# A transformer layer with routed experts: packing and clearing later in body 18, and shorter lags for the first list's tiles

## The chip, the cores and the metric

The kernel runs on one core of a Trainium2 chip. TensorE multiplies matrices, VectorE reduces and adds, ScalarE applies functions, GpSimd does small arithmetic and issues indirect transfers, and SyncE issues the other transfers. The metric is the time of one execution in microseconds of device time, the median over several executions. The program is written without automatic scheduling: every engine has its own list of instructions, and they wait for each other by semaphores.

## The reference

The input is 16 batches of 256 rows with 128 values. Per batch: causal attention with 16 heads of 8, a projection, residual and two layer norms. Then each of the 4096 rows is routed to the best two of 14 experts, each a two-layer network (128 to 256 to 128) with a Gelu between, and the two answers are added with softmax weights, clipped and normalised again:

```python
x = layernorm(x + attention(x, w_qkv, w_proj, b_proj, ln_gamma, ln_beta))
top2_p, top2_i = top_k(softmax(x @ gate_w.T), 2)
w = top2_p / top2_p.sum(-1)
all_out = gelu(x @ w1[e] + b1[e]) @ w2[e] + b2[e]      # for the two experts e of each row
x = layernorm(x + clip(x + w[0] * out0 + w[1] * out1, -100, 100))
```

## The kernel before

**Attention as a pipeline of bodies.** Every engine runs the same bodies t = 0 to 21, each with eight slots u = 0 to 7 (`NP` = 8, `B` = 16 batches). In body t, batch t is loaded and projected, batch t - 3 has its scores and exponentials (`scores` on TensorE, L890 on ScalarE, one unit per slot, eight units per batch), batch t - 4 its values, heads and projection, batch t - 5 its layer norms, its gate and its two best experts, and batch t - 6 gets numbers for its rows, which GpSimd then writes with four indirect scatters to `sorted_rows` in memory, sorted by expert (L803; `scatters` at L539 says in which slot each of the four stands). Bodies 18 to 21 are the end of this pipeline: scores end early in body 19, the last batch (15) has its norm in body 20 and is numbered in body 21.

**The experts' work as two lists of tiles.** A tile is 128 sorted rows of one expert. There are 77 places for them: a first list of K1 = 30 tiles, which can be made from the first 11 batches, and a second one of 47. The first list is written by VectorE in `first_list`, at the end of body 17; TensorE transposes it (`turn_list`, L1634) at the front of body 18, and VectorE packs it into words (`pack`, L1176) that SyncE and VectorE read as register values. In the same place `clear_pad` (L1132) clears a buffer of padding rows, which SyncE and GpSimd write to memory much later (L658, L830).

**Steps of a tile and their lags.** A function `layers` (TensorE L1601, ScalarE L869, VectorE L1093) and `send` (GpSimd L752) are called with a step s, and each does in step s what is due for tiles with smaller numbers. For tile n:

- VectorE copies the expert's weights into one of six buffers in step n (L1100), and the rows' numbers in step n + 1 (L1105).
- TensorE transposes the rows in step n (L1606), ScalarE copies them in step n (L874).
- TensorE runs the hidden layer (L1617) and ScalarE the Gelu (L880) in step n + 2.
- TensorE runs the second layer (L1624) in step n + 4.
- VectorE adds the bias (L1109) and GpSimd scatters the result rows to `results` (L757) in step n + 5.

`first_steps` (L425) spreads the first list's steps over the last bodies: steps 0 to 5 in slots 2 to 7 of body FIRST = 19, then one step a slot in bodies 20 and 21, up to step 21. Steps 22 to 34 follow behind the bodies, and then `run_tiles` runs the second list. The calls stand at the end of a slot on TensorE, ScalarE and GpSimd, and at written-out places in VectorE's body (`steps(t, u)`).

**Orders that matter here.** In body 18 VectorE's list is: pack, clear the padding, statistics of y (L1263, L1283), read of the ranks (L1287), yg (L1305), row numbers (L1270), ys (L1316), its statistics (L1324, L1329), reciprocals of the heads' sums and the heads (L1247, L1253). TensorE's values of quad 2 (L1571, slot 2) wait until VectorE has read the ranks (`rank_read`), since both use one bank of the accumulator memory. In body 19 TensorE's slot 3 has the values of quad 3, slots 4 and 5 turn the heads (L1579), slot 6 transposes x2 (L1752, which waits for ScalarE's L934 and through it for GpSimd's constants L764 to L769) and the heads (L1757), slot 7 has the gate (L1658) and the projection. VectorE's top-8 (L1351) needs the gate. GpSimd's list has, per body, the first norm's constants (L793, L795) in slot 0, the second norm's (L764 to L769) in slot 4, four scatters of sorted rows and, in the last three bodies, one result scatter a slot. The result buffers form a ring of `YR` = 10, and SyncE reads `results` back only when all 77 scatters have landed (L670 to L672).

Of the kernel before, what the change touches and what calls it, by code (L numbers as in the profile page):

```python
# [13 lines left out]
P = 128  # L14
# [12 lines left out]
def transformer_layer(nc, x, w_qkv, w_proj, b_proj, ln_gamma, ln_beta, gate_w, w1, b1, w2, b2, out):  # L27
# [64 lines left out]
    with ExitStack() as ctx:  # L92
# [342 lines left out]

        def early_tile(step):

            def is_tile(n):
                return 0 <= n < K1

            def at(s):
                step(s, s % XR, s // XR, is_tile)

            return at
# [6 lines left out]
        def run_tiles(eng, body):  # L451

            def is_tile(n):
                return K1 <= n < TILES

            for s in range(K1, TILES + 5):
                body(s, s % XR, s // XR, is_tile)
# [247 lines left out]
        def _(pool):  # L705
# [126 lines left out]
            for s in range(AFTER, K1 + 5):  # L832
                early_tile(send)(s)
# [30 lines left out]
        def _(act):  # L864
# [4 lines left out]
            def layers(s, q, turn, is_tile):  # L869
                if is_tile(s):  # L870
                    act.wait_ge(rows_turned, s + 1)

                    after(act, h_ready, FC * (s - HR + 1))
                    act.copy(rows_t[:, s % HR], turned(s)).then_inc(rows_copied, 1)  # L874
                if is_tile(s - 2):

                    after(act, layer2_done, s - 2 - HR + 1)
                    for f in range(FC):
                        act.wait_ge(h_ready, FC * (s - 2) + (f + 1 if s - 2 >= K1 else FC))
                        act.activation(hT[:, (s - 2) % HR, f], hidden_of(s - 2, f), ACT.Gelu,  # L880
                                       bias=expert_now[(s - 2) % XR][:, AT_B1 + f:AT_B1 + f + 1]).then_inc(gelu_done, 1)
# [91 lines left out]
            for s in range(AFTER, K1 + 5):  # L973
                early_tile(layers)(s)
# [36 lines left out]
        def _(dve):  # L1011
# [81 lines left out]
            def layers(s, q, turn, is_tile):  # L1093
# [13 lines left out]
                if is_tile(s - 5):  # L1107
                    dve.wait_ge(layer2_done, s - 4)
                    dve.tensor_tensor(y_rows[:, (s - 5) % YR, 0:D], second(s - 5), expert_now[(s - 5) % XR][:, AT_B2:AT_W2],  # L1109
                                      ALU.add).then_inc(y_biased, 1)  # L1110
# [91 lines left out]
            def body(t, r, lap):  # L1202
# [71 lines left out]
                if t == B + 2:  # L1274
                    pack(M[1], K1, 0, 0, 1)
                    clear_pad()
# [30 lines left out]
                if on(t - 6) and t < B + 5:  # L1307
                    number_rows()
                steps(t, 2)
# [100 lines left out]
            for s in range(AFTER + 1, K1 + 5):  # L1410
                early_tile(layers)(s)
# [81 lines left out]
        def _(pe):  # L1493
# [107 lines left out]
            def layers(s, q, turn, is_tile):  # L1601
# [5 lines left out]
                if is_tile(s - 2):  # L1607
                    pe.wait_ge(rows_copied, s - 1)
                    pe.wait_ge(expert_ready, s - 1)

                    after(pe, gelu_done, FC * (s - 3))
                    if s - 2 == K1:

                        pe.wait_ge(gelu_done, FC * K1)
                        pe.wait_ge(y_biased, K1)
                    for f in range(FC):
                        pe.matmul(hidden_of(s - 2, f), expert_now[(s - 2) % XR][:, f * P:f * P + P], rows_t[:, (s - 2) % HR],  # L1617
                                  start=True, stop=True).then_inc(h_ready, 1)
                if is_tile(s - 4):
                    pe.wait_ge(gelu_done, FC * (s - 3))  # L1620

                    after(pe, y_biased, s - 5)
                    for f in range(FC):
                        last = pe.matmul(second(s - 4), hT[:, (s - 4) % HR, f],  # L1624
                                         expert_now[(s - 4) % XR][:, AT_W2 + f * D:AT_W2 + f * D + D],
                                         start=(f == 0), stop=(f == FC - 1))
# [10 lines left out]
            def body(t, r, lap):  # L1637
                for u in range(NP):
                    m, i = m_unit(t, u)
# [124 lines left out]
                    for s in first_steps(t, u):  # L1764
                        early_tile(layers)(s)
# [12 lines left out]
            for s in range(AFTER + 1, K1 + 5):  # L1778
# [69 lines left out]
```

## Time and profile before

| | us |
|---|---|
| median of 3 runs | 435.67 (434.43 to 438.76) |
| the profiled execution | 436.51, of which 434.8 are the span of its instructions |
| mean granted TensorE clock in it | 0.923 of full speed |

All times below are microseconds from the start of the span unless marked ns. A line of the timeline says: start, duration, engine, line of the kernel, operation, output and input by the program's names, how many instructions were merged, and in square brackets how long the engine had been idle just before and what ended that. PE is TensorE, DVE is VectorE, ACT is ScalarE, POOL is GpSimd, SP is SyncE. Names cover buffers that share memory: q_stack and k_stack also hold the experts' weights, flat the padding.

### The profile page before, as it was taken

What the parts mean: (1) busy time and instruction counts of PE and PEld (TensorE: products, weight loads), DVE (VectorE), ACT (ScalarE), POOL (GpSimd) and SP (SyncE); (2) the same over time, 40 slices, a digit from 0 to 9 for tenths busy, and PEclk for the clock granted to TensorE, in tenths of its full rate; (3) what the DMA queues carried; (4) which work ended last, traced back from release to release, by engine and by line L of the source; (5) the groups of instructions that cost most, each with busy time, mean ns of one, the idle gap of its engine ahead of it and who ended that gap; (6) DMA issues with size and microseconds to landing.
All of it is one profiled execution on the core that took longest, in us unless ns stands there. A gap on an engine that the chain in (4) does not pass through costs nothing. (4 is left out here: it accounts for less than half of the span.)

```text
span 434.8 us, 12845 instructions
## 1 busy us (share of the span) xinstructions
PE 350.4 (81%) x4145; PEld 257.7 (59%) x4145; DVE 320.5 (74%) x1056; ACT 263.7 (61%) x624; POOL 290.4 (67%) x455
## 2 busy tenths in 40 slices
PE   5558899899889988998988878759768999993950
PEld 4335556566556655665555535648658989881950
DVE  6766588888888888888888854675844999950695
ACT  2115667777777877777677747636537777660154
POOL 6512255788877887797776634787777777774380
PEclk9558999999999999999999967997988999998895
DMA  5422234444444444444331141132343333311853
GB/s 127 114 75 64 77 91 104 122 124 114 113 119 120 111 116 115 122 115 124 97 95 56 40 76 33 50 86 68 93 153 100 102 100 98 98 54 37 263 165 117
DMA packets 72974, 44.02 MB, mean 101 GB/s; under 512 B 13233, under 2 KB 68931, under 8 KB 72796
## 3 DMA queue, kind: packets, MB, share of 16 engines
q1 hardware_dynamic: 66650, 33.11, 28.8%
q0 software_dynamic: 4640, 9.36, 6.6%
q10 hardware_dynamic: 1618, 0.73, 0.7%
q8 instruction: 34, 0.56, 0.6%
q14 instruction: 32, 0.26, 0.2%
HBM read 18.54 MB, written 12.36 MB: 71 GB/s over the span
## 5 line engine op out<-in xcount | busy, mean ns | idle before, releaser
L890 ACT ACTIVATE probs<-S 128x768 f32<-128x768 f32 x128 | 103.6, 809 | 37.6 <-PE S L1517 32.4
L757 POOL DMA_INDIRECT results<-tile_rows x77 | 78.2, 1016 | 24.9 <-issue 18.1
L1238 DVE TENSOR_REDUCE row_max<-S 128x4 f32<-128x1024 f32 x64 | 78.0, 1218 | 17.8 <-PE S L1552 17.4
L803 POOL DMA_INDIRECT sorted_rows<-x,row_no x64 | 65.5, 1024 | 32.6 <-DVE row_no L1270 18.6
L1571 PE MATMUL O<-probs,flat 128*32 128x256 f32 (+1 forms) x1024 | 57.5, 344 | 2.2 <-DVE row_chosen L1287 2.2
L1509 PE MATMUL S<-q_stack,k_stack 64*128 64x256 bf16 (+1 forms) x512 | 44.2, 251 | 8.0 <-ACT probs L890 6.3
L776 POOL TENSOR_SCALAR_AFFINE_SELECT probs<-probs 128x256 f32<-128x256 f32 x104 | 39.3, 404 | 10.0 <-ACT probs L890 9.7
L1238 DVE TENSOR_REDUCE row_max<-M 128x8 f32<-128x1024 f32 (+1 forms) x32 | 39.0, 1219 | 9.4 <-PE M L1552 9.4
L1571 PEld LDWEIGHTS O<-probs,flat 128*32 128x32 f32 x1024 | 27.5, 112 | 24.6 <-issue 6.8
L810 POOL TENSOR_TENSOR flat<-rest,flat 128x512 bf16<-128x512 f32 x16 | 18.6, 1164 | 32.7 <-ACT flat L910 23.1
L1546 PE MATMUL S<-k_stack,q_stack 64*128 64x256 bf16 (+1 forms) x320 | 26.6, 263 | 7.6 <-DVE row_max L1238 6.0
L1509 PEld LDWEIGHTS S<-q_stack,k_stack 64*128 64x128 bf16 x512 | 17.4, 95 | 25.1 <-ACT probs L890 15.0
L880 ACT ACTIVATE hT<-S,k_stack 128x128 f32<-128x128 f32 x76 | 23.7, 363 | 10.9 <-PE S L1617 10.5
L880 ACT ACTIVATE hT<-S,q_stack 128x128 f32<-128x128 f32 x78 | 24.4, 365 | 4.0 <-PE S L1617 3.6
L1100 DVE COPY q_stack<-experts 128x642 f32 x39 | 22.6, 581 | 5.7 <-DVE tile_rows L1109 4.3
L1100 DVE COPY k_stack<-experts 128x642 f32 x38 | 22.6, 596 | 4.1 <-DVE tile_rows L1109 3.2
L1617 PE MATMUL S<-rows_t,k_stack 128*128 128x128 f32 x152 | 25.0, 291 | 0.0
L1624 PE MATMUL M<-k_stack,hT 128*128 128x128 f32 x132 | 22.8, 298 | 2.5 <-DVE tile_rows L1109 2.1
L934 ACT ACTIVATE x<-ys,centre,rstd 128x128 f32<-128x128 f32 x32 | 14.0, 486 | 17.4 <-POOL centre L769 17.4
L1617 PE MATMUL S<-rows_t,q_stack 128*128 128x128 f32 x156 | 24.0, 277 | 0.0
L1624 PE MATMUL M<-q_stack,hT 128*128 128x128 f32 x116 | 20.0, 296 | 4.7 <-DVE tile_rows L1109 4.2
L1546 PEld LDWEIGHTS S<-k_stack,q_stack 64*128 64x128 bf16 x320 | 11.2, 97 | 18.0 <-issue 9.4
(271 smaller groups left out, 886.1 us busy)
## 6 DMA issues: line engine op xcount, KB each, us to landing
q_stack<-flat SPq DMA_DIRECT2D x96, 64.0 KB
k_stack<-flat SPq DMA_DIRECT2D x85, 64.0 KB
tile_rows<-sorted_rows SPq DMA_DIRECT2D x77, 64.5 KB
experts<-in_L_ffn_w_dram SPq DMA_DIRECT2D x28, 128.0 KB
xin<-in_L_attn_target_dram SPq DMA_DIRECT2D x16, 128.0 KB, 3.1
xres<-in_L_attn_target_dram SPq DMA_DIRECT2D x16, 128.0 KB
out_dram<-probs SPq DMA_DIRECT2D x8, 256.0 KB, 2.3
q_stack<-results SPq DMA_DIRECT2D x7, 256.0 KB, 3.1
```

Source lines behind the costliest of these rows:

```text
L757: pool.indirect_dma_start(results, bass.IndirectOffsetOnAxis(ap=y_rows[:, slot, D:ROW].bitcast(U32), axis=0), y_rows[:, slot, 0:D], None, ...
L776: last = pool.affine_select(out=diag, in_=diag, compare_op=ALU.is_ge, fill=0.0, base=0, pattern=[[0, 2], [1, P]], channel_multiplier=-1)
L803: pool.indirect_dma_start(sorted_rows, bass.IndirectOffsetOnAxis(ap=row_no[:, q * 2 * TT + n:q * 2 * TT + n + 1], axis=0), x2[:, q, n % 2, ...
L880: act.activation(hT[:, (s - 2) % HR, f], hidden_of(s - 2, f), ACT.Gelu, bias=expert_now[(s - 2) % XR][:, AT_B1 + f:AT_B1 + f + 1]).then_in ...
L890: act.activation(probs[:, n].rearrange("p (a q) -> p a q", a=2), S[0][:, :].rearrange("p (a q) -> p a q", a=2)[:, :, 0:T + P], ACT.Exp, sc ...
L1100: dve.tensor_copy(expert_now[q], experts[:, bass.ds(e * SIZE, SIZE)]).then_inc(expert_ready, 1)
L1238: dve.tensor_reduce(row_max[:, s % R, :, g0:g0 + ng, half], maxima_of[i][:, :].rearrange("p (a h k) -> p a h k", a=2, h=ng), X, ALU.max).t ...
L1509: last = pe.matmul(S[0][:, 512 * a + at:512 * a + at + nq], k_stack[rows, b, n, half * P:half * P + P], q_stack[rows, b, n, T - nq:T], sta ...
L1546: pe.matmul(to[:, 512 * a + j * keys:512 * a + j * keys + keys], q_stack[rows, b, g0 + j, half * P:half * P + P], k_stack[rows, b, g0 + j, ...
L1571: last = pe.matmul(O[32 * j:32 * j + 32, T - nq:T], v_flat[:, at:at + 32], probs[:, h // 2, (h % 2) * (T + P) + of:(h % 2) * (T + P) + of ...
L1617: pe.matmul(hidden_of(s - 2, f), expert_now[(s - 2) % XR][:, f * P:f * P + P], rows_t[:, (s - 2) % HR], start=True, stop=True).then_inc(h_ ...
L1624: last = pe.matmul(second(s - 4), hT[:, (s - 4) % HR, f], expert_now[(s - 4) % XR][:, AT_W2 + f * D:AT_W2 + f * D + D], start=(f == 0), st ...
```

## The change

1. On VectorE, in body 18, `pack` moves from the front of the body to behind the row numbers, and `clear_pad` to behind the statistics of ys.
2. The lags become a table. The second list keeps (2, 4, 5, 5) for hidden layer and Gelu, second layer, bias, scatter; the first list gets (1, 2, 3, 3). Its loops behind the bodies end at K1 + 3 instead of K1 + 5.
3. On TensorE the first list's steps move from the end of a slot to its front (step 0 stays at the end of slot 2 of body 19, behind its waits).
4. The later places of the four scatters of sorted rows (slots 3 to 6 instead of 2 to 5) hold from body 19 on instead of body 20.

```diff
+        FIRST_LAGS, LAGS = (1, 2, 3, 3), (2, 4, 5, 5)
+        def lags(is_tile):
+            return FIRST_LAGS if is_tile(0) else LAGS
...
-            return {3: (0,), 4: (1,), 5: (2,), 6: (3,)}.get(u, ()) if t >= B + 4 else {2: (0,), 3: (1,), 4: (2,), 5: (3,)}.get(u, ())
+            return {3: (0,), 4: (1,), 5: (2,), 6: (3,)}.get(u, ()) if t >= B + 3 else {2: (0,), 3: (1,), 4: (2,), 5: (3,)}.get(u, ())
...
             def send(s, q, turn, is_tile):
-                if is_tile(s - 5):
-                    slot = (s - 5) % YR
-                    pool.wait_ge(y_biased, s - 4)
+                n = s - lags(is_tile)[3]
+                if is_tile(n):
+                    slot = n % YR
+                    pool.wait_ge(y_biased, n + 1)
...
-            for s in range(AFTER, K1 + 5):
+            for s in range(AFTER, K1 + FIRST_LAGS[-1]):
...
-                if is_tile(s - 2):
-                    after(act, layer2_done, s - 2 - HR + 1)
+                n = s - lags(is_tile)[0]
+                if is_tile(n):
+                    after(act, layer2_done, n - HR + 1)
...
                 q = (t - 6) % 2
-                if t == B + 2:
-                    pack(M[1], K1, 0, 0, 1)
-                    clear_pad()
...
                     number_rows()
+                if t == B + 2:
+                    pack(M[1], K1, 0, 0, 1)
                 steps(t, 2)
...
                         dve.bn_aggr(moments2[:, i], stats2[:, i]).then_inc(stats2_done, 1)
+                if t == B + 2:
+                    clear_pad()
                 steps(t, 3)
...
             def body(t, r, lap):
                 for u in range(NP):
+                    for s in first_steps(t, u) if (t, u) != (FIRST, 2) else ():
+                        early_tile(layers)(s)
                     m, i = m_unit(t, u)
...
                         pe.wait_ge(exp_done, NP * B)
-                    for s in first_steps(t, u):
-                        early_tile(layers)(s)
+                        early_tile(layers)(0)
```

TensorE's `layers` and VectorE's take their lags from the same table in the same way.

## Rows read from the trace of the kernel before

**Rows 1.** The page: busy time of each engine over the whole span.
```profile
PE 350.4 (81%) x4145; PEld 257.7 (59%) x4145; DVE 320.5 (74%) x1056; ACT 263.7 (61%) x624; POOL 290.4 (67%) x455
```

**Rows 2.** Timeline of POOL, from the first result scatter to the last.
```profile
282.20 1.01 POOL L757 DMA_INDIRECT results<-tile_rows  x1 [2.00 <-DVE tile_rows L1109]
...
291.62 0.25 POOL L764 TENSOR_SCALAR var_eps<-moments 128x2 f32<-128x2 f32 x1
...
318.48 0.95 POOL L830 DMA_INDIRECT sorted_rows<-flat,pad_at  x1 [0.30 <-issue]
...
397.20 0.97 POOL L757 DMA_INDIRECT results<-tile_rows  x1 [0.30 <-issue]
```

**Rows 3.** POOL grouped by line, 282 to 398.2: busy us, mean ns, idle before.
```profile
L757 POOL DMA_INDIRECT results<-tile_rows x77 | 78.2, 1016 | 24.9 <-issue 18.1 <-DVE tile_rows L1109 6.8
```

**Rows 4.** Timeline of DVE, body 18.
```profile
251.87 0.18 DVE L1181 TENSOR_TENSOR expert_part<-M,expert_unit 1x30 f32<-1x30 f32 x1 [2.18 <-PE M L1634]
...
253.12 1.78 DVE L1137 MEMSET flat<- 128x2064 f32 x1 [0.41 <-issue]
...
255.69 0.18 DVE L1287 TENSOR_TENSOR row_chosen<-chosen,O 128x56 f32<-128x56 f32 x1
...
260.81 0.26 DVE L1247 RECIPROCAL inv_sum<-G 128x16 f32<-128x16 f32 x1 [2.15 <-PE G L1579]
```

**Rows 5.** Timeline of PE, body 18: the ranks' last matmul and the values.
```profile
252.70 0.17 PE L1695 MATMUL O<-both,earlier 128*128 128x28 bf16 x1
...
255.92 1.51 PE L1571 MATMUL O<-probs,flat 128*32 128x256 f32 x16 [1.89 <-DVE row_chosen L1287]
```

**Rows 6.** Timeline of ACT: softmax units of batch 15, the first two and the last.
```profile
254.07 0.81 ACT L890 ACTIVATE probs<-S 128x768 f32<-128x768 f32 x1 [0.55 <-PE S L1517]
258.12 0.81 ACT L890 ACTIVATE probs<-S 128x768 f32<-128x768 f32 x1 [3.24 <-PE S L1517]
...
269.55 0.81 ACT L890 ACTIVATE probs<-S 128x768 f32<-128x768 f32 x1 [0.55 <-PE S L1517]
```

**Rows 7.** Timeline of SP: the first row loads of the first list.
```profile
257.72 3.61 SPq L648 DMA_DIRECT2D tile_rows<-sorted_rows  x6
```

**Rows 8.** One stretch: span, us, PE PEld DVE ACT POOL busy, PEclk, DMA, GB/s.
```profile
256.00:257.00 1.00, 1.00 (x14) 0.52 (x16) 0.62 (x3) 0.00 (x0) 0.92 (x2) 0.50 0.70 13
```

**Rows 9.** Timeline of PE, body 19.
```profile
271.06 0.86 PE L1571 MATMUL O<-probs,flat 128*32 128x256 f32 x16
272.17 0.30 PE L1606 MATMUL S<-ident,tile_rows 128*128 128x128 f32 x1 [0.26 <-ACT rows_t L874]
272.40 0.44 PE L1579 MATMUL G<-ident,heads_t 128*128 128x128 f32 x2
...
277.82 0.61 PE L1617 MATMUL S<-rows_t,q_stack 128*128 128x128 f32 x4
...
278.72 0.52 PE L1658 MATMUL M<-gate_t,x2T 128*128 128x14 f32 x4
```

**Rows 10.** Timeline of ACT, body 19.
```profile
270.38 1.28 ACT L968 ACT_TABLE_LOAD   x1
...
271.98 0.37 ACT L924 COPY heads_t<-O 128x256 f32<-128x256 f32 x1
272.51 0.27 ACT L874 COPY rows_t<-S 128x128 f32<-128x128 f32 x1 [0.15 <-PE S L1606]
...
278.47 0.62 ACT L880 ACTIVATE hT<-S,q_stack 128x128 f32<-128x128 f32 x2
```

**Rows 11.** Timeline of DVE, bodies 19 and 20, and the second list's first bias.
```profile
273.10 0.50 DVE L1100 COPY q_stack<-experts 128x642 f32 x1
...
279.27 0.26 DVE L1351 MAX8 top_v_all<-M 128x8 f32<-128x14 f32 x2 [3.00 <-PE M L1658]
...
281.12 0.28 DVE L1109 TENSOR_TENSOR tile_rows<-S,q_stack 128x128 f32<-128x128 f32 x1
...
335.16 0.29 DVE L1109 TENSOR_TENSOR tile_rows<-M,q_stack 128x128 f32<-128x128 f32 x1 [0.74 <-PE M L1624]
```

More of the change, by code:

```diff
@@ L454, in is_tile @@
                 return K1 <= n < TILES
-            for s in range(K1, TILES + 5):
+            for s in range(K1, TILES + LAGS[-1]):
                 body(s, s % XR, s // XR, is_tile)
@@ L972, in _ @@
             run(act, body)
-            for s in range(AFTER, K1 + 5):
+            for s in range(AFTER, K1 + FIRST_LAGS[-1]):
                 early_tile(layers)(s)
@@ L1106, in layers @@
                                     rows[:, (s - 1) % XR, D:ROW].bitcast(U32)).then_inc(ids_copied, 1)
-                if is_tile(s - 5):
-                    dve.wait_ge(layer2_done, s - 4)
-                    dve.tensor_tensor(y_rows[:, (s - 5) % YR, 0:D], second(s - 5), expert_now[(s - 5) % XR][:, AT_B2:AT_W2],
+                n = s - lags(is_tile)[2]
+                if is_tile(n):
+                    dve.wait_ge(layer2_done, n + 1)
+                    dve.tensor_tensor(y_rows[:, n % YR, 0:D], second(n), expert_now[n % XR][:, AT_B2:AT_W2],
                                       ALU.add).then_inc(y_biased, 1)
@@ L1409, in _ @@
             pack(G, LISTED, WORDS1, BLOCKS1, 2)
-            for s in range(AFTER + 1, K1 + 5):
+            for s in range(AFTER + 1, K1 + FIRST_LAGS[-1]):
                 early_tile(layers)(s)
@@ L1606, in layers @@
                     pe.transpose(turned(s), rows[:, q, 0:D], ident[:, :]).then_inc(rows_turned, 1)
[L1607 to L1612, printed above, removed]
+                n = s - lags(is_tile)[0]
+                if is_tile(n):
+                    pe.wait_ge(rows_copied, n + 1)
+                    pe.wait_ge(expert_ready, n + 1)
+                    after(pe, gelu_done, FC * (n - 1))
+                    if n == K1:
                         pe.wait_ge(gelu_done, FC * K1)
@@ L1616, in layers @@
                     for f in range(FC):
-                        pe.matmul(hidden_of(s - 2, f), expert_now[(s - 2) % XR][:, f * P:f * P + P], rows_t[:, (s - 2) % HR],
+                        pe.matmul(hidden_of(n, f), expert_now[n % XR][:, f * P:f * P + P], rows_t[:, n % HR],
                                   start=True, stop=True).then_inc(h_ready, 1)
-                if is_tile(s - 4):
-                    pe.wait_ge(gelu_done, FC * (s - 3))
-                    after(pe, y_biased, s - 5)
+                n = s - lags(is_tile)[1]
+                if is_tile(n):
+                    pe.wait_ge(gelu_done, FC * (n + 1))
+                    after(pe, y_biased, n - 1)
                     for f in range(FC):
-                        last = pe.matmul(second(s - 4), hT[:, (s - 4) % HR, f],
-                                         expert_now[(s - 4) % XR][:, AT_W2 + f * D:AT_W2 + f * D + D],
+                        last = pe.matmul(second(n), hT[:, n % HR, f],
+                                         expert_now[n % XR][:, AT_W2 + f * D:AT_W2 + f * D + D],
                                          start=(f == 0), stop=(f == FC - 1))
@@ L1777, in _ @@
             turn_list(G, 2)
-            for s in range(AFTER + 1, K1 + 5):
+            for s in range(AFTER + 1, K1 + FIRST_LAGS[-1]):
                 early_tile(layers)(s)
```

6 lines of the change are left out of this document (3 added, 3 removed).

## The prediction, made before the changed kernel was run

> **What bounds the kernel now.** I read the page's busy shares first, and they mislead: TensorE has 81% of the span and GpSimd only 67% [rows 1]. The timeline of GpSimd says more. From its first result scatter at 282.20 us, before which it still sat idle for 2.00, to the last, which ends at 398.17, it never rests [rows 2]. The grouped view of this stretch shows it in one line: 77 scatters of a mean 1.016 us, with 24.9 us of idle time before them in all. Take off the first 2.00 and each has 0.30 us, the fixed gap between two indirect transfers [rows 3]. So a scatter costs GpSimd about 1.28 us, and 116 us of the kernel are one full queue. SyncE reads the results back only when all scatters have landed, so the remaining 36.6 us of the span (434.8 - 398.2) hang on that. Hence the test for every edit here is: by how much does it move the moment from which GpSimd's queue is full, and does it make a hole in the queue afterwards? Work that becomes faster on TensorE, VectorE or ScalarE while GpSimd has a backlog is worth nothing.
>
> The run up to 282 is bound otherwise. In body 18 VectorE waits 2.18 us for the transposed list, packs it and clears 1.78 us of padding, all in front of the tables that TensorE needs [rows 4]. TensorE has the ranks ready by 252.87 but its value matmuls stand 1.89 us until VectorE reads them at 255.69 [rows 4, 5]. ScalarE's softmax units show what that costs: the unit at 254.07 ended its usual 0.55 wait plus 0.81 work, the next started 4.05 us later [rows 6]. I take the period without a stall as 0.81 + 0.55 = 1.36.
>
> **Packing and clearing further down (body 18).** VectorE can read the ranks at about 252.92 instead of 255.69, so the next softmax unit starts at 254.07 + 1.36 = 255.43 instead of 258.12: 2.69 us. The pack (from 251.87 to 0.41 before 253.12, 0.84 us, [rows 4]) then lies between the row numbers and the normalisation and still leaves that some 2.5 us earlier than now. SyncE gets its words some 1.9 us later; its first row load stands at 257.72 and TensorE's first transposes come 13 us later, so that is covered [rows 7, 9]; were it not, it would cost those 1.9. The clear (1.78, 0.07, and 0.41 of waits, 2.26 us) falls into the 2.15 us that VectorE idles before 260.81 [rows 4]; but the heads come sooner too, so about 1.2 us of it now lie ahead of them and 0.95 on TensorE's path. I count that in the next step.
>
> There is a second gain. TensorE's granted clock stands at 0.50, its lower level of 1.2 GHz, just behind the stall [rows 8]; a value matmul group takes 1.51 us there [rows 5] and 0.86 when the full clock is back [rows 9]. Laid out with full-clock durations and the late clear, the seven units from 258.12 to 269.55 [rows 6] start at 255.43, 256.80, 258.15 (1.36 apart, the values under the exponentials), 260.55 (heads late by 0.95, then 0.44 and values 0.86 on the path), 261.95, 264.0 (projection and values on the path) and 265.4: 4.15 us earlier, not 2.69. The bounds are 2.7 (the clock falls all the same) and 4.15; I take 4.15, as the stall stands in the rows in front of the fall. The Trainium skill (TensorE: Matmul & The Clock Gate, section on what is actually happening) says that the throttled state is the default and that activity releases it. This agrees with those rows; by it 4.15 is the likelier end, and the same rule speaks against the next part, which puts waits on TensorE.
>
> **TensorE's steps at the front, lags 1, 2, 3 (bodies 19 and 20).** Now the tiles stand ahead of the attention work in TensorE's queue, and each step waits on ScalarE. I follow it in the times of the old trace, before the 4.15 are taken off. ScalarE loads the Gelu table at 270.38 for 1.28 us [rows 10]; the second transpose can only run at 272.17 [rows 9]. Today the value matmuls of 271.06 lie under that load. With the change they come after step 1: transpose and hidden layer until 272.9, values until 273.65 (+1.75). Then, on ScalarE, head copy 0.37, row copy 0.27, two Gelus 0.62 [rows 10], each begun just before the one ahead ends, until 274.8; TensorE's second layer of tile 0 (0.61, as the hidden layer's row [rows 9]) ends at 275.4, and only then come the heads that are turned at 272.40 today: +3.0. VectorE's reciprocal and product (0.55) and the expert's copy (0.50, [rows 11]) reach 276.95; hidden layer, second layer, turned heads again: 277.9 (+3.7). One more such round (heads 0.55, copy 0.50, two layers) puts the transposes of x2 at 280.45, ScalarE's copies and a Gelu hold step 5 until 282.4, and the gate matmuls of 278.72 [rows 9] start at 282.9: +4.2. VectorE's top-8 goes from 279.27 [rows 11] to about 283.45, and everything of VectorE in body 20 is 4.2 later in these times. So body 19 gives back what body 18 gained.
>
> GpSimd meanwhile: the bias of tile 0 ends at 281.40 today and its scatter starts 0.80 later [rows 2, 11]. With the shorter lags the biases of tiles 0, 1 and 2 end at 279.8, 280.85 and 285.6. With scatters of body 19 a slot later, only one stands ahead of the normalisation's constants instead of two; that brings these about 1 us forward, to a ScalarE that is then still held by the ring above: nothing. By 289 to 290 GpSimd has done four result scatters and batch 15's first constants, in the old order as in the new: the earlier start fills the old 2.00 idle, and the later gate opens a new hole of the same size.
>
> Then VectorE is short of tiles. The biases of tiles 4 to 6 end at 290.3, 291.7 and 293.95, GpSimd waits for the first two (0.8 of latency each), and reaches the constants of batch 15 at 296.2. Today that is 291.62 [rows 2], with two scatters fewer done, or 294.2 like for like: 2.0 lost. Behind the gate of body 20 tile 10 is late by another 0.6 (2.3 at half clock, as TensorE stands some 3 us before it), and in body 21 tile 12, behind the ranks of the last batch, by 1.6. From there GpSimd has the last scatters of x2 to do and a backlog again. Sum: 2.0 + 0.6 + 1.6 = 4.2 us of new holes. Bounds: 2.8 if no latency is paid at a hole, 5.6 with the half clock in body 20. I take 4.2.
>
> **Two steps fewer, pad scatter.** The loops end two steps sooner, but TensorE, ScalarE and VectorE are ahead of GpSimd's queue there: nothing. The pad scatter, at 318.48 today, now has 19 result scatters of the first list ahead of it and 11 behind instead of 13: 1.25 + 11 x 1.28 = 15.3 us of queued work. The second list's first bias came 17.0 us after it (335.16 + 0.29 - 318.48) [rows 2, 11], but two table loads and the first list's end held it; I estimate 12. Cost 0, at worst 1.7.
>
> **Sum.** -4.15 + 4.2 = +0.05 us on the profiled execution's 436.51 us (span 434.8 and 1.7 around it), which is 0.84 above the median of the runs, 435.67. On the median: 435.7 us. With its terms at their bounds the likeliest case runs from -1.4 (-4.15 + 2.8) to +2.9 (-2.7 + 5.6): 434.3 to 438.6.
>
> **Rivals.** (1) The ring on TensorE is shorter than I drew it, and the shorter lags do what they can: the first scatter goes out early enough to fill the 2.00 us before 282.20 and no new hole opens. Then -4.15 - 2.0 = -6.15: 429.5 us. For it: GpSimd is the bound and every microsecond by which its queue fills earlier counts in full. Against it: each link of the ring is a row above, and TensorE takes its queue in order. (2) TensorE falls to half clock in body 19, because it now waits several times on ScalarE and VectorE. Of the ring from 272 to 283 some 7.1 us are TensorE's own work (five transposes with hidden layers of 0.72, values 0.86, four second layers of 0.45 net, two turned heads of 0.44 [rows 9]); at 1.51 / 0.86 they take 5.4 more, GpSimd has no backlog to cover it, and the time is 441.1 us, slower. It decides as soon as the granted clock of that stretch is 0.5. For it: the clock fell in body 18 behind gaps of this kind. Against it: it stayed at 1.00 in the old body 19. (3) The moves do nothing at all, because the old stall is only replaced by another wait of the same length: 435.7 us, inside the forecast.
>
> **How the numbers follow.** Likeliest case, with rival 3: 0.50. Rival 1: 0.28. Rival 2: 0.22. A measurement of this kernel can tell about 1% (4.4 us) from no change. Rival 1 lies 1.4% below and rival 2 1.2% above, so faster 0.28, same 0.50, slower 0.22. The range runs from 429.0 to 441.0: down past rival 1's time, up to about rival 2's.
>
> **What would show it.** Right: in body 18 no wait of the value matmuls for the ranks, full clock, and the last softmax unit near 265.4; in body 19 the value matmuls behind a hidden layer, turned heads three microseconds later against the softmax than now, and the top-8 near 279 in spite of the gain; holes of GpSimd before result scatters in bodies 20 and 21 with VectorE's bias as releaser; last scatter within 3 us of 398. Wrong: GpSimd without holes from 276 on (rival 1), a granted clock of 0.5 in body 19 (rival 2), or a hole before the second list's first scatter, which would mean that the pad scatter's place matters.

## The result, and the profile after

| | before | after |
|---|---|---|
| median of 10 runs each, us | 435.82 (434.43 to 438.76) | 441.75 (437.93 to 446.87) |
| ratio of the times, 95% interval | | 1.0118 (1.0079 to 1.0158) |
| the profiled execution, us | 436.51 | 445.67, of which 443.9 are the span |

The changed kernel is slower by 1.2%. Neither the forecast (435.7) nor the first rival (429.5) came about; the time is near the second rival's (441.1): on the forecast's base of 435.67 the ratio makes 440.8, at the upper end of the stated range. The ratio is one of means and leaves out executions over 1.5% above the fastest of their kernel, among them one of the ten of after (446.87) and the profiled one, whose mean granted clock is 0.899; so what is said below of body 19 is read in a second kernel as well, *front_in_19*, which has the same code in that body. The profiled pair differs by 9.2 us and the ratio stands for 5.1: the usual execution loses less than this trace shows.

GpSimd's timeline shows the loss (columns as ahead of the prediction; all line numbers are some 8 to 15 further down than before):

```profile
278.45 1.01 POOL L765 DMA_INDIRECT results<-tile_rows  x1 [5.79 <-DVE tile_rows L1119]
...
287.04 0.98 POOL L765 DMA_INDIRECT results<-tile_rows  x1 [4.37 <-DVE tile_rows L1119]
...
309.22 1.00 POOL L765 DMA_INDIRECT results<-tile_rows  x1 [2.62 <-DVE tile_rows L1119]
...
314.81 1.14 POOL L765 DMA_INDIRECT results<-tile_rows  x1 [3.23 <-DVE tile_rows L1119]
...
406.05 0.97 POOL L765 DMA_INDIRECT results<-tile_rows  x1 [0.30 <-issue]
```

The queue that was full without a break from 282.20 [rows 2, 3] starts 3.75 us earlier now and has holes (idle stretches of GpSimd) in front of result scatters, where VectorE's bias is late. With two more (1.31 and 1.52) the five holes behind the first scatter are 13.05 us; less the usual gap of 0.30 each that is 11.55. Start and holes together make 11.55 - 3.75 = 7.8 of the 8.85 us by which the last scatter is later in this execution (406.05 against 397.20).

Body 18 did what was forecast. ScalarE's softmax units of batch 15, where [rows 6] had the stall:

```profile
252.42 0.81 ACT L899 ACTIVATE probs<-S 128x768 f32<-128x768 f32 x1 [0.55 <-PE S L1528]
253.77 0.81 ACT L899 ACTIVATE probs<-S 128x768 f32<-128x768 f32 x1 [0.55 <-PE S L1528]
...
258.92 0.81 ACT L899 ACTIVATE probs<-S 128x768 f32<-128x768 f32 x1 [0.86 <-PE S L1528]
...
263.90 0.81 ACT L899 ACTIVATE probs<-S 128x768 f32<-128x768 f32 x1 [0.55 <-PE S L1528]
```

From the first to the last of these it is 11.48 us, and 15.48 in [rows 6]: 4.0 gained. The stretch from 256 to 257 now has a granted clock of 1.00 instead of the 0.50 of [rows 8].

Body 19 on TensorE, as [rows 9] before:

```profile
266.52 0.45 PE L1617 MATMUL S<-ident,tile_rows 128*128 128x128 f32 x1 [1.05 <-ACT rows_t L882]
...
267.76 1.51 PE L1582 MATMUL O<-probs,flat 128*32 128x256 f32 x16
...
271.99 0.64 PE L1590 MATMUL G<-ident,heads_t 128*128 128x128 f32 x2
...
273.82 1.19 PE L1629 MATMUL S<-rows_t,q_stack 128*128 128x128 f32 x4 [0.99 <-ACT rows_t L882]
...
275.66 0.64 PE L1590 MATMUL G<-ident,heads_t 128*128 128x128 f32 x2
...
283.09 0.87 PE L1673 MATMUL M<-gate_t,x2T 128*128 128x14 f32 x4
```

The values take 1.51 us here, the price of the lower clock in [rows 5], not the 0.86 of [rows 9]; the hidden layer takes 1.19, not 0.61. The stretch by windows (us, then busy time of PE, PEld, DVE, ACT and POOL, the granted clock, DMA share, GB/s):

```profile
268.00:281.00 13.00, 9.67 (x51) 7.68 (x43) 3.04 (x13) 4.54 (x16) 6.29 (x10) 0.50 0.14 37
```

The same stretch of front_in_19:

```profile
268.00:281.00 13.00, 10.27 (x55) 8.42 (x55) 4.07 (x18) 3.60 (x12) 6.06 (x10) 0.50 0.13 35
```

The row of after shows both things at once: TensorE works 9.67 of 13 us at its lower level of 1.2 GHz, and VectorE only 3.04, because it waits for TensorE. VectorE's rows show why one late engine makes the other late:

```profile
272.66 0.26 DVE L1257 RECIPROCAL inv_sum<-G 128x16 f32<-128x16 f32 x1 [4.65 <-PE G L1590]
272.95 0.29 DVE L1263 TENSOR_TENSOR heads<-G,inv_sum 128x128 f32<-128x128 f32 x1
273.22 0.50 DVE L1109 COPY q_stack<-experts 128x642 f32 x1
...
284.00 0.26 DVE L1362 MAX8 top_v_all<-M 128x8 f32<-128x14 f32 x2 [5.68 <-PE M L1673]
```

TensorE's hidden layer at 273.82 waits for the row copy and for the expert's weights. The profile names ScalarE's row copy, but that copy had ended at 273.14; VectorE's weight copy (the one of 273.22 above) ended at 273.72.

```profile
272.87 0.27 ACT L882 COPY rows_t<-S 128x128 f32<-128x128 f32 x1
```

So the ring is: turned heads (TensorE), reciprocal and heads (VectorE), weight copy behind them (VectorE), hidden and second layer (TensorE), turned heads again. One turn takes 275.66 - 271.99 = 3.67 us.

From the start of the last softmax unit to the gate it was 9.17 us [rows 6, 9], the forecast had 13.35, and after has 19.19.

### The profile page after: what moved, and what is told of

It reads as the page before. It is cut to its first block and busy times, and to the rows that moved or that the text cites. A ratio compares the mean times of both kernels' runs of the same rounds, so it can differ in the third digit from the quotient of the medians.

```text
span 443.9 us, 12845 instructions
## 1 busy us (share of the span) xinstructions
PE 358.0 (81%) x4145; PEld 266.1 (60%) x4145; DVE 319.7 (72%) x1056; ACT 263.5 (59%) x624; POOL 289.1 (65%) x455
## 5 line engine op out<-in xcount | busy, mean ns | idle before, releaser
L765 POOL DMA_INDIRECT results<-tile_rows x77 | 77.1, 1002 | 40.2 <-DVE tile_rows L1119 20.7
L1582 PE MATMUL O<-probs,flat 128*32 128x256 f32 (+1 forms) x1024 | 55.5, 335 | 0.3 <-DVE row_chosen L1294 0.3
L1629 PE MATMUL S<-rows_t,q_stack 128*128 128x128 f32 x156 | 29.0, 317 | 3.6 <-ACT rows_t L882 1.8
L1629 PE MATMUL S<-rows_t,k_stack 128*128 128x128 f32 x152 | 26.7, 304 | 4.8 <-ACT rows_t L882 3.7
L1629 PEld LDWEIGHTS S<-rows_t,q_stack 128*128 128x128 f32 x156 | 24.7, 226 | 5.0 <-issue 2.7
L1629 PEld LDWEIGHTS S<-rows_t,k_stack 128*128 128x128 f32 x152 | 22.8, 215 | 6.5 <-ACT rows_t L882 4.7
```

The source lines that it names most:

```text
L1582: last = pe.matmul(O[32 * j:32 * j + 32, T - nq:T], v_flat[:, at:at + 32], probs[:, h // 2, (h % 2) * (T + P) + of:(h % 2) * (T + P) + of ...
L1629: pe.matmul(hidden_of(n, f), expert_now[n % XR][:, f * P:f * P + P], rows_t[:, n % HR], start=True, stop=True).then_inc(h_ready, 1)
```

## The experiments

The table gathers all of them, with a ratio to the runs of before on the same chip; the columns behind it are from each kernel's profiled execution. The median is of four executions for lags_front_only, steps_at_end, end_old_scatters and filled_19, of six for end_dve_ahead, of eight for filled_lean and of ten for the others. "Gate" is the time from the start of the last softmax unit to the gate matmuls of batch 14 in body 19.

| kernel | median, us | ratio (95% interval) | profiled, us | first and last result scatter | gate |
|---|---|---|---|---|---|
| before | 435.82 | | 436.51 | 282.20, 397.20 | 9.17 |
| after | 441.75 | 1.0118 (1.0079 to 1.0158) | 445.67 | 278.45, 406.05 | 19.19 |
| pack_clear_only | 433.61 | 0.9932 (0.9902 to 0.9963) | 437.03 | 278.81, 397.29 | 10.02 |
| lags_front_only | 444.49 | 1.0160 (1.0091 to 1.0230) | 444.65 | 279.18, 405.70 | 15.69 |
| steps_at_end | 430.58 | 0.9848 (0.9805 to 0.9891) | 431.43 | 274.72, 391.85 | 7.96 |
| old_lags_front | 440.20 | 1.0091 (1.0062 to 1.0120) | 438.14 | 278.48, 398.53 | 10.55 |
| front_in_19 | 439.01 | 1.0023 (0.9983 to 1.0063) | 438.31 | 279.55, 399.04 | 18.19 |
| front_from_20 | 435.41 | 0.9972 (0.9944 to 1.0000) | 436.22 | 273.63, 396.52 | 7.96 |
| end_old_scatters | 429.64 | 0.9824 (0.9775 to 0.9872) | 429.65 | 274.31, 389.97 | 8.68 |
| filled_19 | 442.11 | 1.0118 (1.0071 to 1.0165) | 442.02 | 277.86, 402.34 | 16.52 |
| dve_ahead | 439.60 | 1.0055 (1.0012 to 1.0098) | 436.94 | 273.00, 396.79 | 11.08 |
| filled_lean | 439.87 | 1.0085 (1.0050 to 1.0120) | 439.37 | 274.88, 399.62 | 14.26 |
| lags_at_end | 432.93 | 0.9920 (0.9889 to 0.9951) | 433.38 | 278.03, 393.72 | 8.69 |
| end_dve_ahead | 429.29 | 0.9824 (0.9797 to 0.9851) | 429.65 | 274.06, 390.02 | 8.53 |

**The change in its parts.** First the parts of the change were taken singly: packing and clearing on the kernel before; the changed kernel without them; the changed kernel with TensorE's steps back at the slot's end; and the changed kernel with the old lags.

*pack_clear_only*: the kernel before, with

```diff
-                if t == B + 2:
-                    pack(M[1], K1, 0, 0, 1)
-                    clear_pad()
...
+                if t == B + 2:
+                    pack(M[1], K1, 0, 0, 1)
                 steps(t, 2)
...
+                if t == B + 2:
+                    clear_pad()
                 steps(t, 3)
```

> Only the packing and clearing move; lags, TensorE's steps and the scatters stay as before. Theory A (the loss of the change is made in TensorE's queue in body 19, and body 18 gains on its own): the value matmuls of body 18 wait no more for the ranks, the last softmax unit starts about 4 us earlier against body 18's first one, GpSimd's first result scatter comes 4 us earlier and the queue behind it stays full: about 431.7 us, 4 below before. Theory B (GpSimd's queue takes the gain away whatever comes first): 435 to 437 us.

It is faster by 0.7%, 3.0 us (1.6 to 4.3 by the interval), between the two theories. The first scatter comes 3.4 us earlier, but in the profiled execution the queue does not stay full: ahead of the second list's first scatter there is a hole that the kernel before has not. First VectorE's wait in the kernel before, then in this one, then this one's TensorE, VectorE and GpSimd at the start of the second list:

```profile
324.10 0.15 DVE L1105 COPY tile_rows<-tile_rows 128x1 uint32<-128x1 uint32 x1 [3.07 <-DMA results<-tile_rows]
```
```profile
322.59 0.15 DVE L1105 COPY tile_rows<-tile_rows 128x1 uint32<-128x1 uint32 x1 [4.81 <-DMA results<-tile_rows]
```
```profile
331.14 1.17 PE L1618 MATMUL S<-rows_t,q_stack 128*128 128x128 f32 x4
335.06 0.29 DVE L1109 TENSOR_TENSOR tile_rows<-M,q_stack 128x128 f32<-128x128 f32 x1 [1.20 <-PE M L1625]
336.12 1.09 POOL L757 DMA_INDIRECT results<-tile_rows  x1 [2.94 <-DVE tile_rows L1109]
```

VectorE's copy of row numbers waits for a result buffer to come free in both kernels, but longer here (4.81 us), and ends only 1.5 us earlier than in before. Then TensorE's first three hidden layers of the second list run at half clock (1.06 to 1.17 each, 0.61 to 0.68 in before), which takes most of the rest: the second list's first bias comes at 335.06, as in before (335.16, [rows 11]), and GpSimd, whose queue is ahead by then, stands. In this execution nothing of the earlier start is left at the last scatter (397.29 against 397.20). But it is the longest of the ten (437.03, 3.4 above their median), and there is no trace of a usual one. The wait and the clock were read from this trace and not tried by themselves.

*lags_front_only*: the changed kernel, without part 1:

```diff
-                if t == B + 2:
-                    pack(M[1], K1, 0, 0, 1)
                 steps(t, 2)
...
+                if t == B + 2:
+                    pack(M[1], K1, 0, 0, 1)
+                    clear_pad()
                 if on(t - 5):
                     measure_y()
```

> All of the change but the packing and clearing, which stay at the front of body 18. Theory A: the gain of body 18 is gone and the loss stays: about 445 us, 4 above the changed kernel. Theory B (the moved packing itself costs something in bodies 19 to 21, as the clear lies in front of the heads): no slower than the changed kernel, 438 to 441 us.

The parts 2 to 4 alone cost 1.6%, as theory A has it. Its holes are like those of after (4.12, 1.64, 1.54, 3.23 and 1.52 behind the first scatter). Its TensorE has the list of after in body 19, but in the profiled execution the full clock held until 278, so it shows the ring at full clock:

```profile
274.06 0.38 PE L1589 MATMUL G<-ident,heads_t 128*128 128x128 f32 x2
...
276.64 0.38 PE L1589 MATMUL G<-ident,heads_t 128*128 128x128 f32 x2
...
278.22 1.07 PE L1628 MATMUL S<-rows_t,k_stack 128*128 128x128 f32 x4 [1.09 <-issue]
```

One turn takes 2.58 us, against 3.67 at half clock in after. The idles of about 1 us ahead of the hidden layers are there at full clock too.

*steps_at_end*: the changed kernel, with

```diff
                 for u in range(NP):
-                    for s in first_steps(t, u) if (t, u) != (FIRST, 2) else ():
-                        early_tile(layers)(s)
...
-                        early_tile(layers)(0)
+                    for s in first_steps(t, u):
+                        early_tile(layers)(s)
```

> The changed kernel with TensorE's steps back at the end of their slots; the lags of 1, 2, 3, 3 stay. Theory A (the place at the front is what puts ScalarE's and VectorE's waits ahead of the attention work): the value matmuls of quad 3 lie under the table load again, the gate of body 19 comes about 3 to 4 us earlier, no half clock in body 19: 430 to 434 us. Theory C (the short lags alone make the ring, wherever the steps stand): 438 to 442 us, with holes of GpSimd in bodies 19 to 21 as in the changed kernel.

It is 1.5% faster than before, within theory A's range, so one of the four parts turns the sign of the whole. From 274.72 to 391.85 GpSimd never waits more than 0.30:

```profile
391.85 0.97 POOL L765 DMA_INDIRECT results<-tile_rows  x1 [0.30 <-issue]
```

and body 19 on TensorE is at full clock:

```profile
268.94 0.38 PE L1590 MATMUL G<-ident,heads_t 128*128 128x128 f32 x2
...
269.86 0.68 PE L1629 MATMUL S<-rows_t,q_stack 128*128 128x128 f32 x4 [0.43 <-DVE q_stack L1109]
...
270.82 0.38 PE L1590 MATMUL G<-ident,heads_t 128*128 128x128 f32 x2
...
273.63 0.52 PE L1671 MATMUL M<-gate_t,x2T 128*128 128x14 f32 x4
```

The turned heads follow each other in 1.88 us instead of 3.67. By the 2.58 of lags_front_only, 1.09 of this is the clock. The other 0.70 is the order: the heads stand ahead of the layers, and VectorE works on heads and weights while TensorE runs a layer, instead of the two taking turns.

*old_lags_front*: the changed kernel, with

```diff
-        FIRST_LAGS, LAGS = (1, 2, 3, 3), (2, 4, 5, 5)
+        FIRST_LAGS, LAGS = (2, 4, 5, 5), (2, 4, 5, 5)
```

> The changed kernel with the old lags 2, 4, 5, 5 for the first list as well; TensorE's steps stay at the front of the slots. If the place alone costs (theory A in its strong form): 437 to 442 us. If place and short lags cost only together (a step at the front waits for a Gelu or a copied expert of the slot just before): only the first transposes wait, some 1 to 2 us in body 19, and body 18's gain is kept: 431 to 435 us.

With the steps at the front the short lags are worth nothing that can be told (1.0091 against 1.0118, the intervals overlap). Against pack_clear_only the front costs 1.0091 - 0.9932 = 1.6% here (6.9 us), with the old lags and without a half clock in body 19: the ring there is short (gate after 10.55, granted clock 1.00 from 268 to 281). But of the next five second layers three stand 1.1 to 1.2 us behind biases that VectorE has later in its list and one 0.6 behind a Gelu, and GpSimd has holes of 1.70 and 2.68 at 299 and 304.

**In which bodies the front costs.** *front_in_19* has the front in body 19 alone, *front_from_20* in bodies 20 and 21 alone:

```diff
-                    for s in first_steps(t, u) if (t, u) != (FIRST, 2) else ():
+                    for s in first_steps(t, u) if t == FIRST and u != 2 else ():
```
```diff
-                    for s in first_steps(t, u) if (t, u) != (FIRST, 2) else ():
+                    for s in first_steps(t, u) if t > FIRST else ():
```

(each with the other bodies' steps at the slot's end).

> The changed kernel with TensorE's steps at the slot's front in body 19 alone; in bodies 20 and 21 they stand at the slot's end. Theory A: the ring of body 19 (gate 284 to 289 where the steps at the end have it at 273.6) is the loss, and bodies 20 and 21 add little: 438 to 442 us, first hole of GpSimd 4 to 6 us and the holes behind 300 us gone or under 2 us in sum. Rival B: the front costs as much in bodies 20 and 21: 434 to 436.

> The changed kernel with TensorE's steps at the slot's end in body 19 and at its front in bodies 20 and 21. Theory A: 430.5 to 433 us, first result scatter at 275 to 276 us and no hole over 1.5 us before the second list. Rival B: 434 to 438, with holes of 4 us in sum behind 290 us.

Both theories were half right. Against steps_at_end, body 19's front costs 1.0023 - 0.9848 = 1.75% (7.6 us) and that of bodies 20 and 21 another 1.24% (5.4 us); together 13.0, and after stands 2.70% (11.8 us) above steps_at_end. So the two losses add up within their intervals, and I had thought too little of the second. In front_in_19 GpSimd stands 5.68 ahead of its first scatter, one hole of 3.02 follows, and no more from there; in front_from_20 the early holes are gone, and 2.59 and 3.23 stand at 299 and 305 (two smaller ones, 0.86 and 1.52, come later).

The hole of 3.23 can be followed in the rows of after, body 21, first TensorE's, then VectorE's:

```profile
310.34 1.06 PE L1629 MATMUL S<-rows_t,q_stack 128*128 128x128 f32 x4
311.19 1.06 PE L1637 MATMUL M<-q_stack,hT 128*128 128x128 f32 x4
```

```profile
308.83 0.28 DVE L1119 TENSOR_TENSOR tile_rows<-M,k_stack 128x128 f32<-128x128 f32 x1
...
312.40 0.21 DVE L1294 TENSOR_TENSOR row_chosen<-chosen,O 128x56 f32<-128x56 f32 x1 [3.29 <-PE O L1710]
...
313.75 0.28 DVE L1119 TENSOR_TENSOR tile_rows<-S,q_stack 128x128 f32<-128x128 f32 x1
```

VectorE waits 3.29 us for the ranks, which now stand on TensorE behind two tiles' layers, and the next bias, hence the next scatter (314.81), stands behind that wait in VectorE's list. With the steps at the end the same wait is 0.44:

```profile
297.49 0.21 DVE L1294 TENSOR_TENSOR row_chosen<-chosen,O 128x56 f32<-128x56 f32 x1 [0.44 <-PE O L1708]
```

The layers ahead of these ranks ran at half clock (1.06 each) in every profiled kernel with short lags and the front in body 21, and just ahead of the ranks at full clock (0.61) in steps_at_end. How much of the second loss is the order and how much the clock was not tried.

**Clock or ring.** Two kernels keep TensorE busy where it waits in body 19, with multiplications that nobody reads, ahead of every wait (*filled_19*) or, but for one place, only in the waits (*filled_lean*). From filled_lean, where `filled` stands for steps 1, 3, 4 and 5 of the first list:

```diff
+            def fill(count):
+                for _ in range(count):
+                    pe.matmul(O[:, 256:256 + P], ident[:, :], ident[:, :], start=False, stop=False, skip_group_check=True)
...
+                    if filled and s > 1:
+                        fill(3)
                     pe.wait_ge(rows_copied, n + 1)
```

> The changed kernel, steps at the front, with added multiplications of the identity by itself on TensorE ahead of its waits in steps 1, 3, 4 and 5 (three ahead of the transposes, three ahead of the first layer, two ahead of the second; nobody reads what they add to spare columns). Theory A: half the clock in body 19 is what the front costs beyond the forecast; with the engine kept busy the granted clock from 268 to 281 us is 0.9 to 1.0, the first hole shrinks by 3 to 6 us and the time is 436 to 439. Rival B: the waits alone set it: clock up but 441 or more. If the clock stays at 0.5 the run decides nothing and the added work makes it 442 to 447.

filled_19 has the full clock and no gain (442.11), which is what rival B said. But its fillers stand in the ring themselves: with eight of them a step, turned heads follow each other in 3.31 us, where the same order at full clock takes 2.58 without them. So what the clock gives may be hidden by what the fillers take, and the next run puts them into the waits.

> The changed kernel, with added multiplications of the identity by itself on TensorE only where it waits in body 19: three ahead of the transposes of step 1 and three ahead of the hidden layers of steps 3, 4 and 5 (nobody reads what they add to spare columns). Theory A: with the granted clock kept at 0.9 to 1.0 from 268 to 281 us and no filler in the way, turned heads follow each other in 2.2 to 2.6 us instead of 3.67, the gate starts 3 to 5 us earlier and the time is 436 to 439. Rival B: the clock is up but GpSimd's holes behind 285 us stay and the time is 441 or more.

Its stretch from 268 to 281:

```profile
268.00:281.00 13.00, 9.31 (x75) 8.61 (x76) 5.40 (x26) 6.44 (x23) 7.54 (x10) 1.00 0.17 47
```
```profile
271.38 0.68 PE L1638 MATMUL S<-rows_t,q_stack 128*128 128x128 f32 x4 [0.45 <-ACT rows_t L882]
...
277.97 0.52 PE L1682 MATMUL M<-gate_t,x2T 128*128 128x14 f32 x4
```

The gate comes 14.26 us after the last softmax unit, against 18.19 in front_in_19 and 19.19 in after, whose code in this body is the same but for the fillers. So the half clock is 3.9 to 4.9 us of the way to the gate. The time fell between the two expectations (439.87). Of those 3.9 to 4.9 us the ratios show only 0.33% (1.4 us), and the intervals of filled_lean and after overlap: the holes behind 281 (2.35, 1.64, 1.73, 3.23) remain, and a hidden layer at 282.85 is at half clock again (1.19). With the full clock in body 19 the kernel is still 0.85% slower than before, so most of the loss is not the half clock of this body.

*dve_ahead*: the changed kernel with VectorE's steps 2 and 3 ahead of its heads, which takes the weight copy out of the ring:

```diff
                 steps(t, 3)
+                if t == FIRST:
+                    steps(t, 4)
                 if on(t - 4):
                     invert_sums(0)
...
-                steps(t, 4)
+                steps(t, 5 if t == FIRST else 4)
...
-                steps(t, 5)
+                if t > FIRST:
+                    steps(t, 5)
```

> The changed kernel, with VectorE's steps 2 and 3 (slots 4 and 5 of body 19) moved ahead of its reciprocals and heads of the same slot, so that the experts' weights are copied before VectorE waits for the turned heads. Theory A: the front closes a ring in which each hidden layer waits for a weight copy (0.50) behind the heads (0.55) behind TensorE's turned heads; without it TensorE's two idles of 0.99 us before the hidden layers go, the first result scatter comes 2 to 6 us earlier and the time is 434 to 439 us. Rival B: the ring is ScalarE's, or the half clock falls for other reasons: idles and granted clock stay and the time is 440 to 443.

```profile
268.00:281.00 13.00, 9.12 (x75) 8.26 (x75) 6.54 (x32) 7.64 (x29) 10.60 (x15) 1.00 0.24 61
```
```profile
269.48 0.38 PE L1593 MATMUL G<-ident,heads_t 128*128 128x128 f32 x2
269.70 0.27 PE L1620 MATMUL S<-ident,tile_rows 128*128 128x128 f32 x1
269.81 0.61 PE L1632 MATMUL S<-rows_t,q_stack 128*128 128x128 f32 x4
270.25 0.61 PE L1640 MATMUL M<-q_stack,hT 128*128 128x128 f32 x4
270.70 0.38 PE L1593 MATMUL G<-ident,heads_t 128*128 128x128 f32 x2
```

In the trace theory A holds fully: the idles of 0.99 are gone, the turned heads follow each other in 1.22 us (2.58 at full clock with the copy in the ring), and the first scatter goes out at 273.00 with no wait for a bias. This also shows that the releaser which the profile named for the hidden layer was the wrong one. The median, 439.60, is just outside A's range; the profiled execution took 436.94. Of the ten executions four took 435.0 to 436.9 at mean granted clocks of 0.927 to 0.932, and six 439.1 to 440.6 at 0.917 to 0.922. What differed in the six is not in a trace here. Behind body 19 the holes of bodies 20 and 21 are there as in front_from_20 (2.43 and 3.23).

**The lags and the scatters.** *lags_at_end* is the kernel before with the short lags alone. *end_old_scatters* is steps_at_end with the scatters of sorted rows where they were:

```diff
-            return {3: (0,), 4: (1,), 5: (2,), 6: (3,)}.get(u, ()) if t >= B + 3 else {2: (0,), 3: (1,), 4: (2,), 5: (3,)}.get(u, ())
+            return {3: (0,), 4: (1,), 5: (2,), 6: (3,)}.get(u, ()) if t >= B + 4 else {2: (0,), 3: (1,), 4: (2,), 5: (3,)}.get(u, ())
```

> The kernel before with the short lags of the first list alone: steps at the slot's end, packing and clearing and the scatters where they were. Theory A: the lags stand on their own and fill the idle before the first scatter: 430 to 433 us, the first scatter 2 to 5 us earlier than the 282.2 of before. Rival B: without the earlier softmax of body 18 they have nothing to fill: 434.5 to 437.

> The changed kernel with TensorE's steps at the slot's end, and the sorted-row scatters in the slots they had before: the lags and the earlier packing remain. Theory A: the lags carry what this version has over packing and clearing alone (433.6 to 430.6): 430 to 431.5. Rival B: the place of the scatters does: 433 to 434.5, with a hole of 2 to 3 us at the start of the second list.

lags_at_end is as theory A had it (432.93), end_old_scatters a little under A's range (429.64). With the steps at the end the short lags are worth 0.8% by themselves and 0.9932 - 0.9824 = 1.1% beside the earlier packing; the later scatters bring nothing (0.9848 with them, 0.9824 without, the intervals overlap).

*end_dve_ahead* is end_old_scatters with the edit of dve_ahead, to see whether the ring matters once the queue is full:

> Earlier packing and clearing, short lags, TensorE's steps at the slot's end, the sorted-row scatters where they were before, and VectorE's steps 2 and 3 ahead of its heads in body 19. Theory A: with the steps at the end GpSimd's queue is already full, so the earlier weight copies gain nothing: 429 to 431 us, ratio 0.980 to 0.987, no hole of GpSimd over 0.5 us between its first and its last result scatter, and a first scatter within 0.7 us of 274.3. Rival B: the weight copies still hold the ring: 426 to 428.5, with the first scatter over 1 us earlier.

The ratio is the same, 0.9824: nothing gained, as GpSimd's queue is full from 274.06. These two are the fastest versions of the study, 1.8% below before.

## Why the prediction was right or wrong

**Body 18: right.** Counted -4.15, measured -4.0 between the same two softmax units and -3.0 (-1.6 to -4.3) in the time of pack_clear_only; the clear in front of the heads cost 0.82 of wait on TensorE where 0.95 was counted. That the clock would stay at its full level after the stall was gone was the right end of the bounds.

**The bound: right.** The kernels of the table are told by when GpSimd's queue gets full and what holes it has: the four without a hole behind the first scatter (lags_at_end, steps_at_end, end_old_scatters, end_dve_ahead) have the four lowest medians, and end_dve_ahead shows that a shorter ring is worth nothing behind a full queue. (A mean of 1.016 and a gap of 0.30 make 1.32 us a scatter, not 1.28; nothing hangs on it.)

**The steps at the front: the links of the ring right, the cost too small.** This is the step that failed. It was counted as +4.2 us; from pack_clear_only to after it is 1.0118 - 0.9932 = 1.86%, 8.1 us. Two terms of it were wrong, the clock here and the holes below.

The ring was laid out at full clock and gave 13.35 us from the last softmax unit to the gate, with 2.5 us from one pair of turned heads to the next. At full clock a turn measures 2.58 in lags_front_only, and filled_lean comes to the gate in 14.26, with fillers of 0.67 in the way of step 5 (276.41 to 277.08 us). So the order of the links and their sizes were drawn right, the weight copy behind the heads included. But in after and front_in_19 the granted clock fell to 0.50. Rival 2 had named that, with its point of decision and a price of 5.4 us; against the drawn ring the price is 19.19 - 13.35 = 5.8 in after and 4.8 in front_in_19. It was put at 0.22 because the clock stood at 1.00 in the old body 19. That one row was too little: of the kernels with the same list on TensorE in body 19, the clock fell at 266.5 in after, at 267.9 in front_in_19, at 278.2 in lags_front_only and not at all in dve_ahead.

That the time is near rival 2's 441.1 is in part luck. The rival put its whole price into the time; filled_lean has the full clock from 268 to 281 and is only 0.33% below after. The rest are holes of GpSimd that were taken too small.

What brings the clock down stays open. The length of an idle of TensorE does not tell it: the old body 19 had a longer one than after, with the hidden layer of 277.82 [rows 9] at full clock (0.61) behind it:

```profile
277.22 0.44 PE L1752 MATMUL M<-ident,x 128*128 128x128 f32 x2 [2.03 <-ACT x L934]
```

The Trainium skill (TensorE: Matmul & The Clock Gate, section on a second failure mode, psum-queue depth-cycling) describes another kernel, in which TensorE idles briefly but often between groups of matmuls and the clock swings between its two levels. The row of 0.50 in after, beside idles of 1.05, 0.75 and 0.99 us, is of that kind, but dve_ahead kept 1.00 behind the same idles of 1.05 and 0.75. The forecast had cited another section of this page as speaking against the part, and still took the full clock.

**The holes: the places nearly right, the sizes too small.** Forecast were 2.0 at tiles 4 and 5, 0.6 at tile 10 (2.3 at half clock) and 1.6 at tile 12, 4.2 in all. After has 11.55, and filled_lean, with the full clock in body 19, still 7.75 (2.35, 1.64, 1.73 and 3.23 less the usual gaps). The two holes in bodies 20 and 21 measure 2.62 and 3.23 in after and 2.59 and 3.23 in front_from_20, less 0.30 each 2.3 and 2.9: tile 10 has the half-clock price, and tile 12 was put too low by 1.3, with its ranks behind layers at half clock as well. The first hole is not at tile 4 but at tile 2 (4.37). The upper bound was also added wrong: with 2.3 in place of 0.6 the holes come to 5.9, not 5.6.

**Pad scatter: not shown.** "Cost 0, at worst 1.7" for the pad scatter's place did not matter in after, which has no hole at the start of the second list. The hole that was named as its sign stands in pack_clear_only (2.94), but there the wait for a result buffer and the half clock explain it as well, and the pad scatter was not tried by itself. In the kernels with the short lags at the end this hole is absent.

**Two steps fewer: not separable** from the lags; nothing in the traces speaks of a gain there.

In sum packing, clearing and short lags gain 6.6 us with the steps at the end (steps_at_end), and the front costs 7.6 us in body 19 and 5.4 in bodies 20 and 21: +6.4, where after has +5.1. That the loss is the front's and not the lags' was not in the prediction, which dealt with both as one step.

## What to carry to other kernels

When work with waits is put ahead of other work in an engine's list, follow what stands behind it around the whole ring of engines: here, turned heads behind the layers, the weight copy behind the heads, and the layers behind the weight copy made two engines take turns. Do not take the clock of a new order from one row of the old one: here the same list of TensorE ran body 19 at 0.50 from 268 us on in two profiled executions, and at full clock until 278 in a third. And try parts of a change with different places apart; the same shorter lags are a gain of about 1% at the slot's end and nothing that can be told at its front.

## What was not expected of the hardware

**The clock at the same code.** front_in_19 and dve_ahead have the same instructions on TensorE up to this point of body 19, and the same idle of 1.05 us in it. In the one the clock fell right behind it, in the other it did not; first front_in_19, then dve_ahead:

```profile
267.73 0.30 PE L1617 MATMUL S<-ident,tile_rows 128*128 128x128 f32 x1 [1.05 <-ACT rows_t L882]
267.87 1.06 PE L1629 MATMUL S<-rows_t,q_stack 128*128 128x128 f32 x4
```
```profile
266.04 0.30 PE L1620 MATMUL S<-ident,tile_rows 128*128 128x128 f32 x1 [1.05 <-ACT rows_t L882]
266.18 0.67 PE L1632 MATMUL S<-rows_t,q_stack 128*128 128x128 f32 x4
```

So at this place one execution says little on the clock. It goes with the spread of the times: the ten executions of after run from 437.93 us at a mean granted clock of 0.925 to 446.87 at 0.899, and front_in_19's from 434.81 at 0.932 to 440.18 at 0.914, whereas the four of steps_at_end stay within 430.21 to 431.43. In front_in_19 three executions lie at 434.8 to 436.0 (0.930 to 0.935) and seven at 438.3 to 440.2 (0.913 to 0.919), the profiled one among these. That the clock of body 19 is what sets the two groups apart is likely but not shown, as none of the three has a trace.

**A hole that stays open.** Six kernels (after, pack_clear_only, lags_front_only, old_lags_front, front_from_20, dve_ahead) have one more hole of 1.52 us some 80 to 90 us behind their first scatter; the others have not, though front_in_19, filled_19 and filled_lean have earlier holes too. In after:

```profile
369.44 1.10 POOL L765 DMA_INDIRECT results<-tile_rows  x1 [1.52 <-DVE tile_rows L1119]
```

No run here tells its cause.
